# Chunk 0's path through the first layer moved up by some nine steps, with the experts at step 77 and the units at step 317

## The chip, the cores and the metric

The kernel runs on one core of a Trainium2 chip, as one launch. The metric is the device time of that launch in microseconds (us). Matmuls run on PE (TensorE). DVE (VectorE), ACT (ScalarE) and POOL (GpSimd) do the elementwise work, SP (SyncE) issues every DMA. Each engine works through its own instruction list in order and waits at semaphores for the others.

## What is computed

A two-layer model on `x` of 4 sequences, 512 tokens and 128 channels (B, T, D). In each layer `x = x + s * silu(f)`, with `s` a mixer and `f` a feed-forward part, both fed with the layer norm of `x`.

```python
# layer 0, s: a recurrence over the 512 tokens
def step(state, inp):
    p_t, g_t = inp
    state = jnp.tanh(p_t + state)
    return (state, g_t * state)
# layer 0, f: attention over the 4 sequences of each token (16 heads of 8), then 8 experts
qkv = hn @ in_proj_w.T + in_proj_b
x1 = x + softmax(q k / sqrt(8), causal) v @ out_proj_w.T + out_proj_b
rp = softmax(layernorm(x1) @ router_w.T); topw, topi = top_k(rp, 2)
hmid = gelu(einsum('th,ehf->tef', hn2, w1))
y = einsum('tef,efh->th', hmid * gates[:, :, None], w2)
# layer 1, s: per token, attention among its own 16 heads of 64; f: a policy picks one of 8 experts
# per sequence from the last token, then out = hidden + 0.3 * (gelu(...) @ w2 @ Wo)
x = x + s * g
```

## The kernel before

The tokens are cut into 4 chunks (CH) of 128 tokens by 4 sequences. Layer 1 runs in 8 **units** of 256 rows.

The recurrence is the **chain**: 512 steps, and in each one DVE adds the last state to a column of a PSUM bank (`chain_sum`, L1763) and ACT takes the tanh (`chain_state`, L1204). DVE waits for ACT of the step before, ACT for DVE of the same step. All else that DVE and ACT do is written by Python generators ("streams"), which are drawn on between chain steps under a budget of estimated microseconds a step. DVE draws on `experts`, then `units`, `front`, `filler`, ACT on `gelus`, `units`, `front`, in this order of rank. A stream holds itself back with `until(n)`: it emits nothing before chain step n. So the tables of step numbers at the top of the file (`XNT_STEP`, `QK_STEP`, `HEADS_STEP`, `ATT_EXP_STEP`, `ATTT_STEP`, `H2T_STEP`, `MOE_STEP`, `UNIT_STEP` and others) fix the place of each instruction in the lists of DVE and ACT. Nothing of it is decided at run time: an instruction that stands behind step n waits for its semaphore there, and holds up the chain step behind it on its engine.

PE and POOL have no steps. Their lists are written out by hand and paced by semaphores alone.

**The front** is layer 0 without the experts. For each chunk c: norm of x and its transpose (`turn_xn`, copied by ACT as `xnT`), input of the chain (`proj_px`), q, k and v (`heads` on PE L655, read by DVE at L1347), products q k (POOL L490), scores (DVE `att_scores`), exp (ACT), probabilities (DVE `att_probs`), products with v (POOL L500 to L509), their transpose (`sum_att`, PE L663, copied by ACT as `attT`), output projection (`proj`, PE L649), sum and statistics (DVE `attention_sum`, from L1388), deviation (POOL L458), norm to `z_tok` (DVE L1262), transpose (`turn_h2`, copied by ACT as `h2T`, L1017), router (PE L649) and choice of experts (DVE `logits`, `choose`, from L1400). The results of PE for the front pass through two PSUM banks in turn, in the order of the list `FRONT`; a use waits until the use two places ahead of it has been read.

**The experts.** 32 rounds (4 chunks by 8 experts): `hidden` on PE (L708), GELU on ACT (L1106, from step 86 + 7 i, and 14 more for i of 16 and above), `mix_out` on PE (L718), and the gated sum on DVE (L1564). Work of the front for later chunks stands between rounds on PE.

**The units** of layer 1. For unit u: q and k (PE L811, copied at L1118 and L1584), v (PE L831, L1631), block scores (PE L860, DVE L1600), softmax (`centre`, ACT exp, `probs` from L1615), a spreading of the probabilities on POOL (L583), transposes (PE L875, ACT L1142), values (PE L889, ACT L1133), output projection (`attention_out`, PE L900, DVE L1638). Unit 0 starts at step 326 and each unit has 42 steps: `unit_step(u, n)` is 356 + 42 u + n.

Two places tie the units to the chain. In unit 1 chunk 2's states are used, in unit 3 those of chunk 3: DVE's stream of unit 3 reads

```python
if u == STATE_UNIT[1]:
    yield from until(T)
    yield from gated_state(3)
    yield from prep_state(3)
```

so that it stops until step 511 is done, and PE stands behind it: `turn_state(3)` waits for `gated_state(3)` ahead of `scores(4, ...)` and `attention_out(3)`. `gated_state` is L1298 and `prep_state` begins at L1313.

Of the kernel before, what the change touches and what calls it, by code (L numbers as in the profile page):

```python
# [30 lines left out]
B, T, D = 4, 512, 128  # L31
# [20 lines left out]
         + [("qkv", 1, b) for b in range(B)] + [("xnT", 2), ("att", 0), ("proj", 0), ("xnT", 3),  # L52
            ("h2T", 0), ("router", 0), ("att", 1), ("proj", 1)] + [("qkv", 2, b) for b in range(B)]
# [7 lines left out]
XNT_STEP = (0, 25, 48, 64)  # L61
QK_STEP = 27
QK_STEP_1 = 55
HEADS_STEP = (15, 44)
ATT_EXP_STEP = (33, 62, 158, 159)
ATTT_STEP = (56, 92, 180, 190)
H2T_STEP = (77, 131, 207, 238)
GATE_STEP = 250
ROUTER_EXP_STEP = 84
MOE_STEP = 86  # L70
# [7 lines left out]
UNIT_STEP = 326  # L78
GATED_STEP = (253, 261, 386)
STATE_STEP = (277, 304)  # L80
# [5 lines left out]
Z_TANH_STEP = (276, 280, 302, 350)  # L86
PREP_STEP = (266, 270, 322, 370)
# [34 lines left out]
def build(nc, ins, out):  # L122
    with ExitStack() as ctx:
# [312 lines left out]
        def _(gp):  # L436
# [19 lines left out]
            def deviation(ln, c):  # L456
                gp.wait_ge(var_ready[ln][c], 1)
                nc.gpsimd.tensor_tensor(rstd[:, ln, c, :], var[:, ln, c, :], exps[:], ALU.pow).then_inc(rstd_ready[ln][c], 1)  # L458

            def norm(ln, c, src, dst):  # L460

                gp.wait_ge(rstd_ready[ln][c], 1)
                for b in range(B):
                    ins_ = nc.gpsimd.tensor_scalar(dst[:, c, b, :], src[:, c, b, :], mv[:, ln, c, b, 0:1],
                                                   rstd[:, ln, c, b:b + 1], ALU.subtract, ALU.mult)
                ins_.then_inc(normed[ln][c], 1)
# [65 lines left out]
            deviation(0, 3)  # L532
            norm(0, 3, x_tok, xn_tok)
            deviation(1, 0)
            second_norm(2)
            plus_bias(1)
            second_norm(3)
            pv_products(1)
# [81 lines left out]
        def _(pe):  # L620
# [12 lines left out]
            def turn_xn(c):  # L633
                pe.wait_ge(normed[0][c], 1)
                turn(fill(("xnT", c)), xn_tok[:, c]).then_inc(front_ready, 1)
# [61 lines left out]
            turn_xn(3)  # L697
            turn_h2(0)
            router(0)

# [38 lines left out]
            sum_att(1)  # L739
            for i in range(CH * E):  # L740
# [3 lines left out]
                if i == 0:  # L744
                    proj(1)
                if i == 1:
                    heads(2, (0, 1))
# [250 lines left out]
        def _(act):  # L998
# [55 lines left out]
            def front():  # L1054
# [9 lines left out]
                yield from att_exp(1)  # L1064
                yield from until(XNT_STEP[3])
                yield from copy(("xnT", 3), xnT)
                yield from until(H2T_STEP[0])
                yield from copy(("h2T", 0), h2T, cols0[:, 4:5], cols0[:, 3:4])
# [150 lines left out]
        def _(dve):  # L1219
# [254 lines left out]
            def filler():  # L1474
                yield from norm0(1)
                yield from norm0(2)
                yield from until(20)
                yield from norm(0, 1, x_tok, xn_tok)
                yield from norm0(3)

            def front():

                yield from until(3)
# [19 lines left out]
                yield from until(slot[0] + 2)  # L1503
                yield from att_probs(1)
                yield from norm(1, 0, x1, z_tok)
# [42 lines left out]
                yield from until(GATED_STEP[2])  # L1548
                yield from gated_state(2)
# [145 lines left out]
            def units():  # L1695
# [10 lines left out]
                for u in range(UNITS):  # L1706
                    if u + 1 < UNITS:
                        for n in range(4):
                            yield from until(unit_step(u, 2 * n + 2))
                            yield from v_copy(u + 1, n)  # L1710
                        if u == XN2_UNIT[1]:
                            yield from evac_xn2T(3)
                        yield from until(unit_step(u, 10))
                        yield from k_copy(u + 1, 0)
                    if u + 1 < UNITS:
# [133 lines left out]
```

## Time and profile before

| | |
|---|---|
| median of 3 runs | 461.01 us (460.64 to 467.68) |
| the profiled execution, its own time | 463.25 us |
| its span, first to last instruction | 461.4 us |
| mean granted TensorE clock | 0.937 of full speed |
| busy: PE, DVE, ACT, POOL | 373.9, 289.7, 223.9, 170.0 us |
| chain of work that ended last, by engine | PE 34%, DVE 25%, "issue" 17%, POOL 12%, ACT 9% |

The page of the profile gives the busy time of each engine, the span in 40 slices, the chain of work that ended last and the costliest groups. The times of single instructions below come from the timeline of one engine: start and length in us, engine, line, what it writes and reads, its shape and count, and in brackets how long the engine had been idle before it and what ended that. Rows of consecutive equal instructions are merged.

### The profile page before, as it was taken

The page shows a single profiled execution, that of the slowest core. Times are in us where ns is not written, and L with a number is a line of the kernel's source. Part 1 is how long each engine was busy: PE and PEld are TensorE (multiplying, and loading weights), DVE is VectorE, ACT ScalarE, POOL GpSimd, SP SyncE. Part 2 cuts the span into 40 slices and gives each one's busy share as a digit, 9 for nine tenths or more (in the row PEclk, how much of TensorE's full clock was granted, in tenths as well). Part 3 has the DMA queues.
Part 4 walks back from the last instruction along what each step waited for, and adds up shares of the span by engine and source line. Part 5 has one row for each costly group of instructions (what it writes and reads, how often), then busy time and mean ns, then how long its engine had stood idle before and what let it go on. Part 6 is the DMA issues. An engine that isn't in the chain of part 4 may idle for free.

```text
span 461.4 us, 13351 instructions
## 1 busy us (share of the span) xinstructions
PE 373.9 (81%) x5268; PEld 275.5 (60%) x5268; DVE 289.7 (63%) x1125; ACT 223.9 (49%) x908; POOL 170.0 (37%) x222
## 2 busy tenths in 40 slices
PE   2654389997886999999868589886988979998965
PEld 1222257664665576677538468676776864686855
DVE  2685857867657668667767668583566623845381
ACT  1233474456744666555546338374280624460712
POOL 4089760333821835035302403433034510060631
PEclk9957569999899999999998899998899999999999
DMA  7910000000000000000036804334062490064631
GB/s 213 395 56 1 0 2 0 0 3 0 1 1 2 0 2 1 1 1 1 3 92 127 147 4 119 70 92 97 2 142 46 101 178 0 2 138 73 144 78 37
DMA packets 44050, 27.38 MB, mean 59 GB/s; under 512 B 35411, under 2 KB 40532, under 8 KB 43476
## 3 DMA queue, kind: packets, MB, share of 16 engines
q1 hardware_dynamic: 43988, 26.54, 24.2%
q8 instruction: 41, 0.67, 0.6%
q14 instruction: 21, 0.17, 0.1%
HBM read 17.09 MB, written 9.44 MB: 58 GB/s over the span
## 4 chain that ended last, share of the span: by engine, by line
PE 34%; DVE 25%; issue 17%; POOL 12%; ACT 9%; DMA 2%; DVEq 0%; SPq 0%; ACTq 0%; POOLq 0%
PE bank L718 7%; PE bank L708 7%; DVE bank L1763 6%; PE bank L900 5%; PE bank L811 4%; ACT state L1204 4%; POOL sums_words L583 4%; DVE x L1564 3%; POOL heads_words L500 2%; PE bank L655 2%; DVE xn_tok L1631 2%; PE bank L860 2%; DVE x L1288 2%; DVE heads_words L1584 2%; DMA v_by_token<-xn_tok 1%
## 5 line engine op out<-in xcount | busy, mean ns | idle before, releaser
L1204 ACT ACTIVATE state<-bank 128x4 f32<-128x4 f32 x512 | 91.3, 178 | 145.1 <-DVE bank L1763 142.2
L1763 DVE TENSOR_TENSOR bank<-bank,state 128x4 f32<-128x4 f32 x511 | 85.7, 168 | 67.0 <-ACT state L1204 63.6
L583 POOL TENSOR_TENSOR sums_words<-sums_words,own_token 128x512 f32<-128x512 f32 x32 | 32.4, 1045 | 154.3 <-DVE sums_words L1621 154.3
L718 PEld LDWEIGHTS bank<-w,hg_words 128*128 128x128 f32 x512 | 63.3, 195 | 14.9 <-issue 14.3
L708 PE MATMUL bank<-hnT,w 128*128 128x512 f32 x128 | 66.4, 632 | 6.0 <-ACT hg_words L1106 5.7
L811 PE MATMUL bank<-xn2T,w_qkv 128*64 128x128 f32 x1024 | 61.7, 279 | 9.7 <-DVE xn_tok L1631 7.1
L811 PEld LDWEIGHTS bank<-xn2T,w_qkv 128*64 128x64 f32 x1024 | 57.0, 140 | 17.7 <-DVE xn_tok L1631 12.7
L718 PE MATMUL bank<-w,hg_words 128*128 128x128 f32 x512 | 63.8, 279 | 0.4 <-ACT hg_words L1106 0.4
L1106 ACT ACTIVATE hg_words<-bank 128x256 f32<-128x256 f32 x128 | 48.2, 382 | 10.2 <-PE bank L708 9.7
L1118 ACT ACTIVATE heads_words<-bank,bqk 128x128 f32<-128x128 f32 x128 | 40.4, 367 | 12.1 <-PE bank L811 12.1
L900 PE MATMUL bank<-w_out,z_tok 64*64 64x128 f32 x1024 | 33.6, 286 | 11.1 <-ACT z_tok L1133 6.1
L1564 DVE SCALAR_TENSOR_TENSOR x<-bank,gates,x 128x128 f32<-128x128 f32 x128 | 41.9, 351 | 0.0
L708 PEld LDWEIGHTS bank<-hnT,w 128*128 128x128 f32 x128 | 23.2, 202 | 30.9 <-ACT hg_words L1106 17.7
L458 POOL TENSOR_TENSOR rstd<-var,exps 128x4 f32<-128x4 f32 x12 | 12.3, 1024 | 73.3 <-DVE var L1237 73.3
L900 PEld LDWEIGHTS bank<-w_out,z_tok 64*64 64x64 f32 x1024 | 30.9, 143 | 12.7 <-ACT z_tok L1133 6.7
L1600 DVE TENSOR_REDUCE sums_words<-bank 128x128 f32<-128x512 f32 x32 | 21.1, 685 | 24.1 <-PE bank L860 24.1
L831 PE MATMUL bank<-w_qkv,xn2T 128*128 128x512 f32 x64 | 29.9, 606 | 0.8 <-DVE sums_words L1600 0.8
L515 POOL TENSOR_TENSOR ex<-base_e,ex 128x32 f32<-128x32 f32 x3 | 16.3, 5443 | 31.0 <-DVE ex L1419 31.0
L1584 DVE TENSOR_TENSOR heads_words<-bank,early_words 128x512 f32<-128x512 f32 x32 | 22.0, 686 | 5.8 <-PE bank L811 5.2
L860 PE MATMUL bank<-heads_words 64*64 64x64 f32 x1024 | 20.4, 224 | 4.4 <-issue 4.4
L860 PEld LDWEIGHTS bank<-heads_words 64*64 64x64 f32 x1024 | 20.1, 140 | 5.8 <-issue 5.1
L1631 DVE TENSOR_TENSOR xn_tok<-bank,bv_row 128x512 f32<-128x512 f32 x32 | 21.0, 683 | 2.0 <-DMA v_by_token<-xn_tok 2.0
(152 smaller groups left out, 547.7 us busy)
## 6 DMA issues: line engine op xcount, KB each, us to landing
v_by_token<-xn_tok SPq DMA_DIRECT2D x16, 512.0 KB, 5.1
w<-v_by_token SPq DMA_DIRECT2D x64, 128.0 KB, 3.7
w<-in_w SPq DMA_DIRECT2D x2, 1024.0 KB, 8.4
w_qkv<-in_w_qkv SPq DMA_DIRECT2D x1, 1536.0 KB
ew<-in_experts SPq DMA_DIRECT2D x4, 257.5 KB, 3.5
x_tok<-in_x SPq DMA_DIRECT2D x4, 256.0 KB, 3.0
w_out<-in_w_out SPq DMA_DIRECT2D x1, 1024.0 KB
out_x<-hnT SPq DMA_DIRECT2D x8, 128.0 KB, 3.1
```

The source lines that it names most:

```text
L583: nc.gpsimd.tensor_tensor(pex[:, j, r].rearrange("p n (a g t) -> p (n a g) t", a=2, t=TB), sc1[:, j, r].rearrange("p n g -> p (n g)").unsq ...
L708: pe.matmul(bank[1 + n % 2][:], w1[:, (e * F + f * P):(e * F + (f + 1) * P)], h2T[:, c].rearrange("p b t -> p (b t)"), start=True, stop=Tr ...
L718: mm = pe.matmul(bank[3 + i % 2][:, b * D:(b + 1) * D], hg[:, (FT * i + f) % 4, b * P:(b + 1) * P], w2[:, e, f, :], start=(f == 0 and b == ...
L811: mm = pe.matmul(RING[use % 4][j * HD1:(j + 1) * HD1, n * P:(n + 1) * P], w_qkv[:, part, h * HD1:(h + 1) * HD1], xc(u, j), start=(n == 0), ...
L860: mm = pe.matmul(S[r][j][c * COLS:(c + 1) * COLS, cols], qT[rows, i, :], kT[rows, i, :], start=False, stop=(n == 3 and top == 1), skip_gro ...
L900: mm = pe.matmul(PR[j][top * 64:(top + 1) * 64, 0:D], onT[rows, h, top * 64:(top + 1) * 64], w_out[rows, h, :], start=(h == 0), stop=(h == ...
L1106: o = nc.scalar.activation(hg[:, n % 4, cols], bank[1 + n % 2][:, cols], ACT.Gelu)
L1118: q = nc.scalar.activation(qT[:, :, h * TB:(h + 1) * TB], RING[2 * quad % 4][:, n * P:(n + 1) * P].rearrange("p (i t) -> p i t", t=TB), AC ...
L1204: nc.scalar.activation(state[:, t // P, :, t % P], PX[t // P % 2][:].rearrange("p (b t) -> p b t", b=B)[:, :, t % P], ACT.Tanh).then_inc(c ...
L1564: ins_ = nc.vector.scalar_tensor_tensor(out=x1[:, c, b, :], in0=bank[3 + i % 2][:, b * D:(b + 1) * D], scalar=gates[:, c * B + b, e:e + 1] ...
L1584: nc.vector.tensor_tensor(kT[:, :, hs].rearrange("p i (h t) -> p h i t", t=TB), RING[(2 * quad + 1) % 4][:].rearrange("p (h i t) -> p h i ...
L1763: nc.vector.tensor_tensor(now, now, prev, ALU.add).then_inc(chain_sum, 1)
```

## The change

Nothing is added or taken out: the same instructions are issued, in another order. The steps of chunk 0's and chunk 1's readers in the front go down by 5 to 10, except `XNT_STEP[3]`, which goes up from 64 to 72. The experts start at step 77 in place of 86, and every step that follows them (router, later chunks, gates, units) goes down by 9; `GATED_STEP[2]` stays at 386. Beside the numbers:

- PE: `turn_xn(3)` stands behind `router(0)` in place of ahead of `turn_h2(0)`, and `FRONT` is changed to fit. `sum_att(1)` stands behind `mix_out(0)` in place of behind `hidden(0)`, `proj(1)` behind `mix_out(1)`.
- POOL: `deviation(1, 0)` comes ahead of `norm(0, 3)`, and `pv_products(1)` ahead of `plus_bias(1)` and both `second_norm`.
- DVE: `norm(1, 0)` comes ahead of `att_probs(1)`. `gated_state(2)` moves from the end of the stream `front` into unit 1, behind `k_copy(2, 0)`.

SP's list is the same.

```diff
-         + [("qkv", 1, b) for b in range(B)] + [("xnT", 2), ("att", 0), ("proj", 0), ("xnT", 3),
-            ("h2T", 0), ("router", 0), ("att", 1), ("proj", 1)] + [("qkv", 2, b) for b in range(B)]
+         + [("qkv", 1, b) for b in range(B)] + [("xnT", 2), ("att", 0), ("proj", 0),
+            ("h2T", 0), ("router", 0), ("xnT", 3), ("att", 1), ("proj", 1)] + [("qkv", 2, b) for b in range(B)]
...
-XNT_STEP = (0, 25, 48, 64)
-QK_STEP = 27
-QK_STEP_1 = 55
-HEADS_STEP = (15, 44)
...
-H2T_STEP = (77, 131, 207, 238)
...
-MOE_STEP = 86
+XNT_STEP = (0, 22, 40, 72)
+QK_STEP = 20
+QK_STEP_1 = 50
+HEADS_STEP = (7, 34)
...
+H2T_STEP = (68, 122, 198, 229)
...
+MOE_STEP = 77
...
-UNIT_STEP = 326
-GATED_STEP = (253, 261, 386)
+UNIT_STEP = 317
+GATED_STEP = (244, 252, 386)
...
             deviation(0, 3)
+            deviation(1, 0)
             norm(0, 3, x_tok, xn_tok)
-            deviation(1, 0)
+            pv_products(1)
+            plus_bias(1)
             second_norm(2)
-            plus_bias(1)
             second_norm(3)
-            pv_products(1)
...
             proj(0)
-            turn_xn(3)
             turn_h2(0)
             router(0)
+            turn_xn(3)
...
             hidden(0)
-            sum_att(1)
             for i in range(CH * E):
                 if i + 1 < CH * E and i + 1 != 2 * E:
                     hidden(i + 1)
                 mix_out(i)
                 if i == 0:
+                    sum_att(1)
+                if i == 1:
                     proj(1)
-                if i == 1:
                     heads(2, (0, 1))
...
                 yield from until(slot[0] + 2)
+                yield from norm(1, 0, x1, z_tok)
                 yield from att_probs(1)
-                yield from norm(1, 0, x1, z_tok)
...
-                yield from until(GATED_STEP[2])
-                yield from gated_state(2)
...
                         yield from k_copy(u + 1, 0)
+                        if u == STATE_UNIT[0]:
+                            yield from until(GATED_STEP[2])
+                            yield from gated_state(2)
```

What this does to the lists is shown at three places. In the rows below L1763 (L1764 after the change) is DVE's part of a chain step and L1204 is ACT's; the lines of `units` on DVE carry numbers lower by 2 after the change.

ACT, from the exp of chunk 1's scores (L1024) to the first table load for GELU, before: `xnT` of chunk 3 (L1016) is copied 12 steps ahead of `h2T` of chunk 0 (L1017).

```order
L1024 ACTIVATE early_words<-early_words 128x256
L1204 ACTIVATE state<-bank 128x4 x2
L1016 COPY xnT<-bank 128x256
L1204 ACTIVATE state<-bank 128x4
L1016 COPY xnT<-bank 128x256
L1204 ACTIVATE state<-bank 128x4 x12
L1017 ACTIVATE hnT<-bank,cols 128x256
L1204 ACTIVATE state<-bank 128x4
L1017 ACTIVATE hnT<-bank,cols 128x256
L1204 ACTIVATE state<-bank 128x4 x6
L1032 ACTIVATE ex<-ex 128x32
```

The same place on ACT now.

```order
L1024 ACTIVATE early_words<-early_words 128x256
L1204 ACTIVATE state<-bank 128x4 x12
L1017 ACTIVATE hnT<-bank,cols 128x256
L1204 ACTIVATE state<-bank 128x4
L1017 ACTIVATE hnT<-bank,cols 128x256
L1204 ACTIVATE state<-bank 128x4 x3
L1016 COPY xnT<-bank 128x256
L1204 ACTIVATE state<-bank 128x4
L1016 COPY xnT<-bank 128x256
L1204 ACTIVATE state<-bank 128x4 x3
L1032 ACTIVATE ex<-ex 128x32
```

The two copies of `xnT` have moved behind those of `h2T`, four steps ahead of the router's exp.

DVE in unit 1, from the copy of unit 2's first k (L1584, now L1582) to the second softmax operation, before.

```order
L1584 TENSOR_TENSOR heads_words<-bank,early_words 128x4x32x4
L1763 TENSOR_TENSOR bank<-bank,state 128x4 x2
L1615 TENSOR_REDUCE m<-sums_words 128x32
L1763 TENSOR_TENSOR bank<-bank,state 128x4 x2
L1618 RECIPROCAL m<-m 128x32
```

The same place on DVE now.

```order
L1582 TENSOR_TENSOR heads_words<-bank,early_words 128x4x32x4
L1764 TENSOR_TENSOR bank<-bank,state 128x4 x2
L1298 SCALAR_TENSOR_TENSOR heads_words<-heads_words,state 128x256
L1764 TENSOR_TENSOR bank<-bank,state 128x4
L1298 SCALAR_TENSOR_TENSOR heads_words<-heads_words,state 128x256
L1764 TENSOR_TENSOR bank<-bank,state 128x4
L1613 TENSOR_REDUCE m<-sums_words 128x32
```

The two operations of `gated_state(2)` now stand between the copy and the softmax of unit 1.

DVE at the end of the chain, from the last copy of unit 4's k to `gated_state(3)` (L1298), before.

```order
L1584 TENSOR_TENSOR heads_words<-bank,early_words 128x4x32x4
L1763 TENSOR_TENSOR bank<-bank,state 128x4
L1584 TENSOR_TENSOR heads_words<-bank,early_words 128x4x32x4
L1763 TENSOR_TENSOR bank<-bank,state 128x4 x9
L1298 SCALAR_TENSOR_TENSOR heads_words<-heads_words,state 128x256 x2
```

The same place on DVE now.

```order
L1582 TENSOR_TENSOR heads_words<-bank,early_words 128x4x32x4
L1764 TENSOR_TENSOR bank<-bank,state 128x4
L1582 TENSOR_TENSOR heads_words<-bank,early_words 128x4x32x4
L1764 TENSOR_TENSOR bank<-bank,state 128x4 x18
L1298 SCALAR_TENSOR_TENSOR heads_words<-heads_words,state 128x256 x2
```

Between unit 3's last copy and `gated_state(3)` there are 18 chain steps in place of 9.

## Rows read from the trace of the kernel before

**Rows 1.** Stretches: us, busy us (x) of PE, PEld, DVE, ACT, POOL, PEclk, DMA
```profile
14.00:62.00 48.00, 23.62 (x60) 12.70 (x59) 35.30 (x162) 18.44 (x98) 34.33 (x59) 0.65 0.23 90
62.00:217.00 155.00, 142.28 (x750) 97.99 (x749) 108.84 (x536) 89.85 (x401) 61.22 (x69) 0.97 0.00 1
```

**Rows 2.** Line L1204, the chain's tanh, in five stretches: count, ns, first and last start
```profile
L1204 ACT ACTIVATE state<-bank x87: 160/178/185, 13.8 to 62.6; 128x4 f32<-128x4 f32 x87
L1204 ACT ACTIVATE state<-bank x240: 159/178/194, 62.6 to 217.1; 128x4 f32<-128x4 f32 x120
L1204 ACT ACTIVATE state<-bank x9: 177/178/213, 340.4 to 344.2; 128x4 f32<-128x4 f32 x9
...
L1204 ACT ACTIVATE state<-bank x8: 177/178/178, 13.8 to 17.0; 128x4 f32<-128x4 f32 x8
L1204 ACT ACTIVATE state<-bank x7: 177/178/178, 42.2 to 44.7; 128x4 f32<-128x4 f32 x7
```

**Rows 3.** Timeline of DVE around the end of the chain, 344 to 354 us
```profile
344.53 0.76 DVE L1298 SCALAR_TENSOR_TENSOR heads_words<-heads_words,state 128x256 f32<-128x256 f32 x2 [0.31 <-ACT state L1204]
...
353.08 0.49 DVE L1638 TENSOR_TENSOR hnT<-bank,rows 128x128 f32<-128x128 f32 x2 [2.79 <-PE bank L900]
```

**Rows 4.** Timeline of PE, 255 to 346 us: a long idle time, and the chain's end
```profile
255.53 1.16 PE L889 MATMUL bank<-sums_words,w 64*64 64x64 f32 x64
260.15 1.80 PE L889 MATMUL bank<-heads_words,w 64*64 64x64 f32 x64 [3.46 <-ACT heads_words L1142]
...
345.35 0.65 PE L630 MATMUL bank<-ident,heads_words 128*128 128x128 f32 x4 [0.20 <-DVE heads_words L1298]
346.17 1.10 PE L860 MATMUL bank<-heads_words 64*64 64x64 f32 x64
```

**Rows 5.** Timeline of DVE, 20 to 61 us, the front of chunk 0
```profile
20.23 0.62 DVE L1347 SCALAR_TENSOR_TENSOR heads_words<-bank,again,early_words 128x384 f32<-128x384 f32 x1
...
49.08 0.42 DVE L1388 TENSOR_TENSOR x<-bank,sums_words 128x256 f32<-128x256 f32 x1 [0.50 <-PE bank L649]
...
55.28 1.29 DVE L1262 TENSOR_SCALAR z_tok<-x,mv,rstd 128x128 f32<-128x128 f32 x1
60.83 0.19 DVE L1400 COPY lg<-bank 128x32 f32<-128x32 f32 x1
```

**Rows 6.** Timeline of POOL, 24 to 57 us
```profile
24.10 3.35 POOL L490 TENSOR_TENSOR heads_words<-heads_words 128x128 f32<-128x128 f32 x4 [6.33 <-DVE heads_words L1347]
...
35.23 3.69 POOL L500 TENSOR_TENSOR heads_words<-early_words,heads_words 128x128 f32<-128x128 f32 x10 [0.43 <-DVE early_words L1379]
...
41.82 3.31 POOL L490 TENSOR_TENSOR heads_words<-heads_words 128x128 f32<-128x128 f32 x4 [0.32 <-DVE heads_words L1347]
...
46.22 3.13 POOL L464 TENSOR_SCALAR xn_tok<-x_tok,mv,rstd 128x128 f32<-128x128 f32 x4
52.06 1.03 POOL L458 TENSOR_TENSOR rstd<-var,exps 128x4 f32<-128x4 f32 x1 [2.71 <-DVE var L1237]
...
55.24 1.26 POOL L520 TENSOR_TENSOR sums_words<-xn_tok,early_words 128x512 f32<-128x512 f32 x1
```

**Rows 7.** Timeline of PE, 56 to 77 us: into the experts
```profile
56.63 1.12 PE L630 MATMUL bank<-ident,z_tok 128*128 128x128 f32 x4 [6.11 <-DVE z_tok L1262]
58.92 1.87 PE L649 MATMUL bank<-w_router,hnT 128*128 128x8 f32 x8 [1.17 <-ACT hnT L1017]
...
64.81 1.12 PE L663 MATMUL bank<-ident,heads_words 128*128 128x128 f32 x4 [0.40 <-POOL heads_words L509]
...
74.99 1.88 PE L708 MATMUL bank<-hnT,w 128*128 128x512 f32 x4
```

**Rows 8.** Timeline of ACT, 64 to 65 us: the end of the first GELU
```profile
64.47 0.39 ACT L1106 ACTIVATE hg_words<-bank 128x256 f32<-128x256 f32 x1
```

**Rows 9.** Timeline of DVE, 277 to 291 us: unit 1
```profile
278.85 0.68 DVE L1615 TENSOR_REDUCE m<-sums_words 128x32 f32<-128x512 f32 x1
...
290.39 0.69 DVE L1600 TENSOR_REDUCE sums_words<-bank 128x128 f32<-128x512 f32 x1 [1.33 <-PE bank L860]
```

More of the change, by code:

```diff
@@ L59 @@
 FRONT_BANKS = 2
-XNT_STEP = (0, 25, 48, 64)
-QK_STEP = 27
-QK_STEP_1 = 55
-HEADS_STEP = (15, 44)
-ATT_EXP_STEP = (33, 62, 158, 159)
-ATTT_STEP = (56, 92, 180, 190)
-H2T_STEP = (77, 131, 207, 238)
-GATE_STEP = 250
-ROUTER_EXP_STEP = 84
-MOE_STEP = 86
+XNT_STEP = (0, 22, 40, 72)
+QK_STEP = 20
+QK_STEP_1 = 50
+HEADS_STEP = (7, 34)
+ATT_EXP_STEP = (26, 56, 149, 150)
+ATTT_STEP = (48, 88, 171, 181)
+H2T_STEP = (68, 122, 198, 229)
+GATE_STEP = 241
+ROUTER_EXP_STEP = 76
+MOE_STEP = 77
 MOE_PERIOD = 7
@@ L77 @@
 ACT_FREE_US = 0.4
-UNIT_STEP = 326
-GATED_STEP = (253, 261, 386)
-STATE_STEP = (277, 304)
+UNIT_STEP = 317
+GATED_STEP = (244, 252, 386)
+STATE_STEP = (268, 295)
 UNIT_STEPS = 42
@@ L85 @@
 FFN_UNIT = 4
-Z_TANH_STEP = (276, 280, 302, 350)
-PREP_STEP = (266, 270, 322, 370)
+Z_TANH_STEP = (267, 271, 293, 341)
+PREP_STEP = (257, 261, 313, 361)
 def moe_step(i):
@@ L1064, in front @@
                 yield from att_exp(1)
+                yield from until(H2T_STEP[0])
+                yield from copy(("h2T", 0), h2T, cols0[:, 4:5], cols0[:, 3:4])
                 yield from until(XNT_STEP[3])
                 yield from copy(("xnT", 3), xnT)
-                yield from until(H2T_STEP[0])
-                yield from copy(("h2T", 0), h2T, cols0[:, 4:5], cols0[:, 3:4])
                 yield from until(ROUTER_EXP_STEP)
@@ L1476, in filler @@
                 yield from norm0(2)
-                yield from until(20)
+                yield from until(15)
                 yield from norm(0, 1, x_tok, xn_tok)
@@ L1481, in front @@
             def front():
-                yield from until(3)
+                yield from until(2)
                 dve.wait_ge(front_ready, FRONT_AT[("bias", 0)] + 1)
```

## The prediction

> **What bounds the kernel now.** I read the page first: no engine is busy over 81% of the span, and the chain of work that ended last passes from engine to engine, so each stretch needs its own reading. The table by stretches gives it [rows 1]. From 14 to 62 us, the front, PE is busy 23.6 of 48 us at a granted clock of 0.65, and DVE 35.3: results wait here for readers that stand at a fixed step. From 62 to 217 us, the experts, PE is busy 142.3 of 155 us (92%): it is the bound, and what starts it earlier is worth something only if PE then finds work without holes.
>
> Then I counted the chain's steps, by its tanh [rows 2]. A step with nothing beside it takes (44.7 - 42.2) / 6 = 0.417 us. The first 86 take 48.8 us, 0.57 each; the next 239, up to 217 us, take 0.65 each, stretched by what stands between them and by waits. The last eight intervals take 3.8 us, 0.48 each.
>
> Last I looked at what hangs on step 511. Its tanh starts at 344.2 us; `gated_state(3)` on DVE follows at 344.53 [rows 3], and at 345.35 PE transposes the result, released by that very operation, with unit 4's block scores and `attention_out(3)` queued behind it [rows 4]. DVE later waits 2.79 us for `attention_out(3)` [rows 3]. So the time is (time of step 511) + 117 us, and in the 117 us the change moves nothing. The question becomes: when does step 511 end?
>
> **The sum.** From the first expert's steps on, the lists of DVE and ACT are the old ones with nine chain steps fewer ahead of them, up to small shifts in chunk 1's readers, `gated_state(2)` and the end. If the experts start at the same time as before, the chain is nine steps behind, and has to run them at the end, where DVE has 18 steps in place of 9 ahead of `gated_state(3)`. So four terms: when the experts start, `gated_state(2)`, the nine steps, and what the longer wait does to PE.
>
> *Start of the experts*, followed through chunk 0. Step 7 stood at 17.0 us [rows 2]; with the w_in and bias operations one step sooner ahead of it I take 17.2, and DVE's reads of `heads(0)` begin there in place of 20.23 (that wait was the step's: ACT's rows show bare steps until then) [rows 5]. POOL's products q k follow 3.9 us after the first read: 24.10 becomes 21.15 [rows 6]. From there to the products with v POOL took 11.13 us, nearly all its own work (0.43 idle) [rows 6]; with the scores now read at step 20, not held back, I take 11.4: 35.23 becomes 32.6. From there to the end of chunk 1's products q k it is 9.9 us (45.13 - 35.23) [rows 6]: 42.5. DVE's scores of chunk 1 began when these ended; now they begin at step 50, which comes twelve bare steps (5.0 us) after chunk 1's heads are read at about 38.2: 43.2, a gain of only 1.9. Their 3.4 us end at 46.6; the sum with the projection then waited 0.50 for PE to 49.08 [rows 5], now it need not, so it starts at 46.7, 2.4 earlier. POOL's deviation goes from 52.06 to 49.7 and ends at 50.7 [rows 6].
>
> Now DVE norms chunk 0 at once, where `att_probs(1)` stood first. But POOL now norms chunk 3 of x in the same moment, 3.13 us in four pieces [rows 6]. Before, the one norm on DVE that met a long POOL instruction (L520, 55.24 to 56.50) took 1.29 us, to just behind POOL's end, where alone it takes 0.34, one chain step each [rows 5, 6]. Without such a meeting the four norms end at 50.8 + 1.65 = 52.45, in turns with POOL at 53.95. I take 53.95, by the nearest row, against 56.57 before: 2.6 earlier.
>
> The page "SBUF — State Buffer" of the Trainium skill, section "Who interferes with whom", says that DVE's fast `tensor_scalar` and any GpSimd instruction exclude each other for a whole instruction, whichever began first going ahead. POOL's norm stands right behind its own deviation and would mostly be first. By the rule the four end at about 53.95, without it at 52.45, and the prediction would be 1.5 us lower. No row shows two such norms meeting: the trace's POOL instruction was a sum of two operands.
>
> From the norm's end to the router's end took 4.22 us (56.57 to 60.79) [rows 5, 7]: now 58.2. But `turn_xn(3)`, 1.12 us at this clock [rows 7], follows the router, and ACT is to copy it at step 72, which I put at 57.1: ACT stands until 59.3, and the chain with it, 2.2 us. Three steps later, at about 60.4, DVE reads the router's logits (60.83 before), and from there to the end of the first GELU, table load included, it was 4.03 us [rows 5, 8]: 64.4 against 64.86. Of 2.6 us gained, 2.1 are given back at that copy. PE then has the same work as before up to `hidden(3)`: it ran without holes from 64.81 to 74.99 [rows 7]; now it starts some 0.45 us sooner, with a hole of about 0.25 for the second GELU at step 80. **Term 1: -0.2 us**, from -1.7 (no meeting with POOL) to +1.2 (a low clock that lasts longer).
>
> *`gated_state(2)`*: its two operations stood where DVE then waited for PE; now they stand ahead of unit 1's softmax (278.85) [rows 9], on which POOL, PE and the block scores at 290.39 wait in turn. Two steps of 0.42 + 0.25 us: up to 1.3. DVE's 1.33 us of waiting there [rows 9] does not hide it, since PE comes later too; ACT's copies, held to steps, may. **Term 2: +0.8**, from 0 to 1.3.
>
> *The nine steps.* 9 times 0.48 [rows 2], with four ACT copies of unit 3 among them as there were copies among the old nine. **Term 3: +4.3**, from 3.8 (bare) to 5.0.
>
> *PE's wait.* PE now stands idle some 4.5 us ahead of `turn_state(3)`. After 3.46 us idle in unit 0, a group of 64 took 1.80 where 1.16 is usual [rows 4]: the granted clock had fallen. The transposes and block scores behind the wait (0.65 and 1.10 us) [rows 4] would take 55% more. **Term 4: +1.0**, from 0 to 1.8.
>
> Together +5.9 us. The profiled execution took 463.25 us (span 461.4), 2.2 above the median of 461.01; it would become 469.1, and the median **466.9 us**.
>
> **Rivals.**
> - *Not slower: the chain, not PE, paces the experts.* Then the front's nine steps are saved at their old 0.57 each, 5.1 us, and the experts keep the lead: 461.0 - 5.1 + 0.8 + 4.3 + 1.0 = 462.0. It is below 461 once the first GELU ends before 58.8. For it: the 0.65 us a step there. Against it: PE's 92%, and the copy at step 72, which puts the steps behind PE's `turn_xn(3)` however early they are. 0.15.
> - *The end is not bound to step 511*, and the nine steps are hidden: 461.0 - 0.2 + 0.8 = 461.6. Against it: PE's release by L1298 [rows 4]. 0.06.
> - *Slower by over 2%: PE keeps its low clock into the experts.* PE does less ahead of them (idle from about 45 to 54 us), and has a hole ahead of `hidden(1)`. The four groups up to `mix_out(1)`, some 7.6 us, would take twice as long at worst; from +3.4 in term 1 on the time is over 470.3. For it: 0.65 in the front [rows 1]. Against: PE is busy without a break from the transposes on, as before. 0.10.
>
> **How the numbers follow.** My forecast, the four terms within their bounds, is 463 to 470 with 0.69. The first two rivals lie at 460 to 462.5, the third at 470.3 to 473. To leave out no more than 0.2 the range goes from 461.5 to 470.3. A measurement of this kernel tells about 2% (9.2 us) from no change: faster by that needs 451.8, which no case gives (0.02 for what I don't see); slower needs 470.2 (0.11); within it 0.87.
>
> **What would show it.** Right: the first GELU's end near 64.4; ACT idle some 2 us ahead of the copy of `xnT` 3; DVE's norms of chunk 0 at 0.8 us each; the last round of experts within 1.5 us of its old time; 18 chain steps in about 8 us with nothing of DVE beside them; `gated_state(3)` at about 349.5. Wrong: a first GELU before 60 us with the experts' end as early; or PE at unit 4's scores before `gated_state(3)`.

## The result, and the profile after

| | median, us | runs | profiled execution, us (span) |
|---|---|---|---|
| before | 460.95 (457.03 to 469.23) | 10 | 463.25 (461.4) |
| after | 468.36 (464.31 to 472.22) | 10 | 464.01 (462.2) |

The ratio is 1.0171, with a 95% interval of 1.0129 to 1.0212: the change costs 7.4 us by the medians, where 5.9 were forecast, and 468.36 lies in the range. That it is slower is clear; whether by more or less than 2% is not. The ratios, here and below, leave out executions more than 1.5% above the fastest of their kernel: two after the change, and in the run without the last nine steps three of 929 us and one of 562. The two profiled executions differ by 0.8 us only, and nothing could be read from their ends: the one of before is above its median, that of after at the foot of its own spread. So before was traced again, in an execution of 458.97 us (span 457.2), and that trace is the one to compare with: it lies 2.0 us below its median, as that of after lies 4.4 below its own. The spans then differ by 5.0 us.

Where the 5.0 us come from is seen in the chain. Here is line L1204, the chain's tanh, in two stretches of the second trace of before (count, ns, first and last start):

```profile
L1204 ACT ACTIVATE state<-bank x327: 158/177/195, 14.5 to 218.6; 128x4 f32<-128x4 f32 x164
L1204 ACT ACTIVATE state<-bank x9: 177/178/214, 336.5 to 340.4; 128x4 f32<-128x4 f32 x9
```

and of after, up to the same place of the units, and then what stands in place of the last nine and behind them:

```profile
L1204 ACT ACTIVATE state<-bank x318: 158/177/187, 14.0 to 216.8; 128x4 f32<-128x4 f32 x159
...
L1204 ACT ACTIVATE state<-bank x9: 177/179/214, 337.1 to 341.0; 128x4 f32<-128x4 f32 x9
...
L1204 ACT ACTIVATE state<-bank x10: 177/178/215, 341.0 to 346.2; 128x4 f32<-128x4 f32 x10
```

At the units' start after is 1.84 us ahead (218.62 and 216.78 us; the first trace of before has 217.47), of which 0.55 is its earlier first step. It is 0.6 us behind where before ends its chain (340.41 and 341.02), and 5.8 behind at its own end (346.23). Between lie three things, from the starts of single steps: 1.47 us lost at 243 to 248 us (from -1.84 to -0.37), in a stretch of low clock (half of full speed, 243.0 to 246.4); 0.9 us in unit 1, where `gated_state(2)` stands now (from -0.22 to +0.68); and 5.2 us for nine steps more. The first is not the change's: one of two traces of before and one of two of after have that low clock.

The stretches of [rows 1] in after:

```profile
14.00:62.00 48.00, 25.72 (x63) 13.16 (x62) 36.58 (x167) 19.42 (x96) 33.75 (x59) 0.72 0.23 90
62.00:217.00 155.00, 141.14 (x753) 97.48 (x753) 106.07 (x526) 87.91 (x396) 62.02 (x69) 0.97 0.00 1
```

PE fits three matmuls more into either stretch: little of nine steps saved. The front, in the timeline of after with all engines together, where DVE norms chunk 0 beside POOL's norm of chunk 3:

```profile
49.68 2.35 POOL L464 TENSOR_SCALAR xn_tok<-x_tok,mv,rstd 128x128 f32<-128x128 f32 x3
49.72 0.48 DVE L1262 TENSOR_SCALAR z_tok<-x,mv,rstd 128x128 f32<-128x128 f32 x1 [0.58 <-POOL rstd L458]
...
51.01 0.34 DVE L1262 TENSOR_SCALAR z_tok<-x,mv,rstd 128x128 f32<-128x128 f32 x1
```

PE from there into the experts:

```profile
51.41 1.11 PE L630 MATMUL bank<-ident,z_tok 128*128 128x128 f32 x4 [6.72 <-DVE z_tok L1262]
...
55.42 1.09 PE L630 MATMUL bank<-ident,xn_tok 128*128 128x128 f32 x4
56.31 3.06 PE L708 MATMUL bank<-hnT,w 128*128 128x512 f32 x4
61.80 3.54 PE L708 MATMUL bank<-hnT,w 128*128 128x512 f32 x4 [2.43 <-ACT hg_words L1106]
...
67.10 0.60 PE L663 MATMUL bank<-ident,heads_words 128*128 128x128 f32 x4
...
73.76 1.88 PE L708 MATMUL bank<-hnT,w 128*128 128x512 f32 x4
```

ACT's copy of `xnT` 3, the first GELU and the copy of the attention sum:

```profile
56.55 0.37 ACT L1016 COPY xnT<-bank 128x256 f32<-128x256 f32 x1 [2.01 <-PE bank L630]
...
61.36 0.39 ACT L1106 ACTIVATE hg_words<-bank 128x256 f32<-128x256 f32 x1
...
67.73 0.37 ACT L1016 COPY heads_words<-bank 128x256 f32<-128x256 f32 x1 [1.48 <-PE bank L663]
```

The transposes of `z_tok` come 5.2 us earlier than in [rows 7], the first GELU ends at 61.75, 3.1 us earlier than in [rows 8]; but `hidden(1)` stands 2.43 us behind that GELU, takes 3.54 us where 1.88 is usual at full clock (the granted clock is low from 62.1 to 65.5), ACT then waits 1.48 us for PE's L663, and `hidden(3)` starts only 1.2 us earlier than in [rows 7].

At the end, PE in the second trace of before:

```profile
341.50 0.66 PE L630 MATMUL bank<-ident,heads_words 128*128 128x128 f32 x4 [0.20 <-DVE heads_words L1298]
...
342.33 1.10 PE L860 MATMUL bank<-heads_words 64*64 64x64 f32 x64
...
345.57 2.73 PE L900 MATMUL bank<-w_out,z_tok 64*64 64x128 f32 x91 [1.05 <-issue]
...
348.26 1.54 PE L860 MATMUL bank<-heads_words 64*64 64x64 f32 x64
```

and in after:

```profile
342.91 0.57 PE L889 MATMUL bank<-heads_words,w 64*64 64x64 f32 x21 [1.25 <-issue]
347.32 1.12 PE L630 MATMUL bank<-ident,heads_words 128*128 128x128 f32 x4 [3.84 <-DVE heads_words L1298]
...
348.80 1.92 PE L860 MATMUL bank<-heads_words 64*64 64x64 f32 x64
350.50 4.50 PE L900 MATMUL bank<-w_out,z_tok 64*64 64x128 f32 x128
...
355.06 1.10 PE L860 MATMUL bank<-heads_words 64*64 64x64 f32 x64
```

PE stands idle 3.84 us ahead of `turn_state(3)` (4.49 in the second trace of after, which lacks the halt of 1.25 us before it) and runs the work behind it at the low clock: from the transposes to the next block scores it is 7.74 us (347.32 to 355.06) where before had 6.76, its halt of 1.05 us included.

### The profile page after: what moved, and what is told of

It is laid out like the page before. It is cut to its first block, busy times and chain, and to the rows that moved or that the text cites. A ratio compares the mean times of both kernels' runs of the same rounds, so it can differ in the third digit from the quotient of the medians.

```text
span 462.2 us, 13350 instructions
## 1 busy us (share of the span) xinstructions
PE 374.6 (81%) x5268; PEld 275.1 (60%) x5268; DVE 286.9 (62%) x1125; ACT 223.2 (48%) x908; POOL 169.3 (37%) x222
## 4 chain that ended last, share of the span: by engine, by line
PE 36%; DVE 25%; issue 17%; ACT 10%; POOL 8%; DMA 2%; SPq 1%; DVEq 0%; ACTq 0%; POOLq 0%
PE bank L708 7%; PE bank L718 7%; DVE bank L1764 6%; PE bank L900 4%; ACT state L1204 4%; PE bank L811 4%; POOL sums_words L583 4%; PE bank L655 3%; DVE x L1562 3%; PE bank L860 2%; DVE xn_tok L1629 2%; DVE x L1288 2%; PE bank L630 2%; DVE heads_words L1582 2%; POOL heads_words L500 2%
## 5 line engine op out<-in xcount | busy, mean ns | idle before, releaser
L1204 ACT ACTIVATE state<-bank 128x4 f32<-128x4 f32 x512 | 91.3, 178 | 139.5 <-DVE bank L1764 136.7
L1764 DVE TENSOR_TENSOR bank<-bank,state 128x4 f32<-128x4 f32 x511 | 85.8, 168 | 73.2 <-ACT state L1204 69.7
L718 PE MATMUL bank<-w,hg_words 128*128 128x128 f32 x512 | 62.6, 275 | 0.4 <-ACT hg_words L1106 0.4
L1582 DVE TENSOR_TENSOR heads_words<-bank,early_words 128x512 f32<-128x512 f32 x32 | 22.0, 686 | 5.8 <-PE bank L811 5.2
```

The source lines that it names most:

```text
L718: mm = pe.matmul(bank[3 + i % 2][:, b * D:(b + 1) * D], hg[:, (FT * i + f) % 4, b * P:(b + 1) * P], w2[:, e, f, :], start=(f == 0 and b == ...
L1204: nc.scalar.activation(state[:, t // P, :, t % P], PX[t // P % 2][:].rearrange("p (b t) -> p b t", b=B)[:, :, t % P], ACT.Tanh).then_inc(c ...
L1582: nc.vector.tensor_tensor(kT[:, :, hs].rearrange("p i (h t) -> p h i t", t=TB), RING[(2 * quad + 1) % 4][:].rearrange("p (h i t) -> p h i ...
L1764: nc.vector.tensor_tensor(now, now, prev, ALU.add).then_inc(chain_sum, 1)
```

## The experiments

The ratios are to the kernel before in the same call. First, **after again**:

> The changed kernel itself, once more, so that the other runs of this call can be compared with it on one chip. If the first measurement holds, 1.013 to 1.021 of the kernel before. If the smaller ratios of the runs with one part taken back (1.005 for gated_state(2), 1.010 for sum_att(1), 1.009 without the last nine chain steps) came from the other chip alone, about 1.010 here.

467.33 us, 1.0154 [1.0097, 1.0212] (span of the trace 462.8): the loss is there in this call too. The foot of the interval leaves room for about 1.010, so the lower ratios of some single runs may in part be their call's. In this trace the last nine steps have no halt among them and take 4.29 us.

**Before again**, the source of the second trace above:

> The kernel before once more, for a second trace of it. Theory: the first trace of before holds a stretch that its common execution does not have, PE's halt of 1.26 us without a releaser at 316.98 and the low clock from 318.4 to 325, worth some 3 to 4 us; without it step 511 ends near 341 to 342 and the span is 457 to 459 us, 4 to 5 us under the trace of the change. Rival: the halt and the low clock are always there; step 511 ends at 344 again, the span is 461 to 462, and the 7 us between the medians do not lie where the two traces differ.

458.97 us, span 457.2, step 511 at 340.41 us: the theory, within 0.6 us. The first trace's halt and low clock belong to that execution and not to the kernel, and had hidden the loss. They are no rarity: a halt at the same matmul (number 2489 of PE's) stands in seven of the other twelve traces.

**PE's place ahead of `turn_state(3)`.** Unit 4's scores and `attention_out(3)` first:

```diff
-                if u == STATE_UNIT[1]:
-                    turn_state(3)
...
+                if u == STATE_UNIT[1]:
+                    turn_state(3)
```

> The changed kernel, with one call moved on PE: turn_state(3) stands behind unit 4's block scores and attention_out(3), no longer ahead of them. Chain and DVE are untouched. Theory 1 (the nine chain steps at the end cost their time because PE stands idle behind turn_state(3), 3.84 us in the profile of the changed kernel, and then runs at its low clock): PE does some 7 us of work in that wait, DVE's waits of 2.36 and 0.73 us behind it go, and the time falls by 3 to 5 us, from 468.4 to about 464. Theory 2 (the loss is in the middle: gated_state(2) in unit 1 and slower experts): the time stays within 1 us. Theory 3 (the chain itself is late, whatever PE does): it falls by at most 1 us, and gated_state(3) starts as late as before.

472.93 us, 1.0206 [1.0125, 1.0287]: not faster, and none of the three theories. PE in its trace:

```profile
357.20 0.66 PE L630 MATMUL bank<-ident,heads_words 128*128 128x128 f32 x4
361.60 3.78 PE L831 MATMUL bank<-w_qkv,xn2T 128*128 128x512 f32 x4 [3.75 <-DVE sums_words L1598]
```

The idle time only moved. DVE's list holds `prep_state(3)`, which needs those transposes, ahead of the block scores, and `project_v(5)` waits for DVE there.

**`gated_state(2)` as DVE's last work of unit 0:**

```diff
-                        if u == STATE_UNIT[0]:
-                            yield from until(GATED_STEP[2])
-                            yield from gated_state(2)
...
+                            if u == STATE_UNIT[0] - 1:
+                                yield from until(GATED_STEP[2])
+                                yield from gated_state(2)
```

> The changed kernel, with gated_state(2) moved on DVE from unit 1 (ahead of its softmax) to step 386, behind the output of unit 0, where DVE waits for PE's block scores anyway. Theory 1: the softmax of unit 1 comes up to 1.3 us earlier, and the time falls by 0.8 to 1.5 us. Theory 2 (the delay is the main loss): it falls by 3 us or more. Theory 3 (the delay is hidden by the fixed steps of ACT): no change.

465.11 us, 1.0050 [1.0013, 1.0087]. By this ratio the place in unit 1 costs some 5 us, as in theory 2. The traces show less: from step 398 to step 421 (numbers of before) the chain takes 13.15 us in both traces of before, 14.05 in all eight with `gated_state(2)` in unit 1, and 13.58 in the four with it taken back. So the move costs 0.9 us, and this run gives half of that back. Where the rest of the ratio comes from no trace shows, and the run below that takes it back together with another does not repeat it.

**`sum_att(1)` back behind `hidden(0)`:**

```diff
             hidden(0)
+            sum_att(1)
...
-                if i == 0:
-                    sum_att(1)
```

> The changed kernel, with sum_att(1) on PE back behind hidden(0), ahead of hidden(1), as in the kernel before. In the profile of the changed kernel PE is idle for 2.43 us ahead of hidden(1), then works at its low clock until 65.5 us, and ACT waits 1.48 us for sum_att(1) at the copy behind it. Theory 1 (the experts' early start of 3.1 us is lost again through this hole): the hole shrinks to under 2 us, the experts run some 1 us earlier, and since the chain's end follows them the time falls by 0.5 to 1.5 us. Theory 2 (PE has slack there): no change. Theory 3 (the order of the change was the better one, since the probabilities of chunk 1 come late): the time rises by 0.5 us or more.

466.02 us, 1.0099 [1.0057, 1.0140]. PE in its trace:

```profile
60.28 0.66 PE L663 MATMUL bank<-ident,heads_words 128*128 128x128 f32 x4 [0.23 <-POOL heads_words L509]
61.93 1.12 PE L708 MATMUL bank<-hnT,w 128*128 128x512 f32 x2 [0.99 <-ACT hg_words L1105]
```

The hole is 0.99 us in place of 2.43, and the clock does not fall behind it. From the chain's first step to the units' start it is 200.65 us (14.81 to 215.46) where after has 202.79 and the second trace of before 204.08. The lead does not reach the chain's end in this trace: step 511 starts at 348.10 us, where after has 346.23. The median fell by more than theory 1 had, but the interval meets that of after.

**The last nine chain steps left out** (the states that they would give are zeros, so this part is not computed):

```diff
-            for t in range(T):
+            for t in range(T - 9):
```

> The changed kernel without the last nine steps of the chain: the states of the last nine tokens of each sequence are left out, and hold zeros. All else, PE's idle place included, is as in the changed kernel, so DVE has 9 chain steps ahead of gated_state(3), as the kernel before has. Theory 1 (nine more steps at the end are the price of the change): the time falls by 4 to 6 us, to the time before within 2 us. Theory 2 (the loss is in the middle): it falls by less than 2 us, as unit 4 then waits for PE instead.

467.73 us, 1.0088 [1.0041, 1.0134]: with the 1.015 to 1.017 of after, the nine steps, with PE's wait for them, are worth 3 to 4 us. That is about half of the loss and lies between the two theories, and the intervals still meet. In its trace PE no longer stands idle ahead of `turn_state(3)`:

```profile
349.51 0.66 PE L631 MATMUL bank<-ident,heads_words 128*128 128x128 f32 x4
```

But the end is not earlier in this one execution: its last step, 502, starts at 346.56 us, as late as step 511 in after, since its units took 5.7 us longer up to there, at a granted clock of 0.93 from 217 to 341 us (0.97 in after), and PE's halts come to 13.6 us in it where after has 9.3.

**Both taken back together**, `gated_state(2)` and `sum_att(1)`:

> The changed kernel with gated_state(2) ahead of unit 1's k copy as DVE's last work of unit 0, and with sum_att(1) back behind hidden(0) on PE. Theory: two losses in two places that add up, the wait of unit 1's softmax for gated_state(2) and PE's hole of 2.43 us ahead of hidden(1) with the low clock behind it. Each alone gave 1.005 and 1.010 where the change gave 1.017, so both give 0.998, 462.5 us where the kernel before takes 463.3; the first round of experts keeps a lead of some 2 us at the units' start. Rival: what one gives is the same slack that the other gives, since DVE and ACT in unit 0 are held to chain steps: 1.004 to 1.006.

465.49 us, 1.0093 [1.0050, 1.0136], outside both theories: as much as `sum_att(1)` back gave alone, and more time than `gated_state(2)` back alone. The sum does not come out in the median. Its trace has a span of 459.5 us and the lead at the units' start (200.54 us from the first step), but the whole idle time ahead of `turn_state(3)` too:

```profile
343.77 1.12 PE L630 MATMUL bank<-ident,heads_words 128*128 128x128 f32 x4 [4.50 <-DVE heads_words L1297]
```

**The nine steps elsewhere.** First in the pause between the two halves of the experts (`MOE_PAUSE` 23, and all later step numbers nine higher):

> The changed kernel with the nine steps put into the pause between the two halves of the experts (23 steps long, not 14), and every step number behind it nine higher, so the end is as in the kernel before: nine chain steps ahead of gated_state(3), not eighteen. First half of the experts as in the change. Theory: PE is the bound in the experts and the nine steps run under it, hidden: the units start at about 217 us still, the end is 4 to 5 us earlier than in the change, PE has no idle stretch ahead of turn_state(3), 1.007 of the kernel before. Rival: the lists of ACT and DVE keep the pace, each expert's readers then stand nine steps later and PE waits for them: the units start 4 to 5 us later and the time is that of the change, 1.017.

476.16 us, 1.0374 [1.0307, 1.0442]: worse than either theory. PE in its trace:

```profile
128.00 1.11 PE L663 MATMUL bank<-ident,heads_words 128*128 128x128 f32 x4 [9.64 <-POOL heads_words L509]
```

The readers of chunk 2's attention are held to steps too. Nine steps later they start POOL's products later, and PE, in its fixed order, stands 9.64 us at `sum_att(2)` with all experts behind it. Then, on the kernel with both parts taken back, ahead of the units:

```diff
-UNIT_STEP = 317
+UNIT_STEP = 326
```

> The run with gated_state(2) and sum_att(1) taken back, and the units from step 326 again, as in the kernel before: the nine chain steps run between the experts and the units and not ahead of gated_state(3). Theory: nine steps with little beside them are paid wherever PE's work hangs on a step, some 4 us. PE's first unit then starts 3 to 4 us later than in the run without this (it was at step 317, 214.9 us), step 511 ends at the same time within 1.5 us, PE's idle place ahead of turn_state(3) falls from 3.8 us to under 1, and the time stays 1.005 to 1.013 of the kernel before. Rival: PE and POOL have work of their own at the experts' end that covers the nine steps; the units start under 1.5 us later, the end comes 3 to 4 us earlier, 0.998 to 1.002.

464.67 us, 1.0066 [1.0028, 1.0104], the theory's ratio and not the rival's. PE in its trace, at the units' start and at the chain's end:

```profile
225.87 4.48 PE L810 MATMUL bank<-xn2T,w_qkv 128*64 128x128 f32 x40 [5.86 <-ACT heads_words L1117]
...
350.31 0.66 PE L630 MATMUL bank<-ident,heads_words 128*128 128x128 f32 x4
```

It waits 5.86 us for ACT's first copy of the units where it waited 1.67, and not at all ahead of `turn_state(3)`. So the steps are paid at either place. One mark of the theory is missed: step 511 starts at 348.27 us, 5.6 later than in the run without this, in an execution of 468.0 us that lies above its median.

**What DVE's norm pays for.** POOL's `plus_bias(1)`, a sum of two operands, ahead of `norm(0,3)`:

```diff
+            plus_bias(1)
             norm(0, 3, x_tok, xn_tok)
             pv_products(1)
-            plus_bias(1)
```

> The changed kernel with POOL's plus_bias(1), a sum of two operands, moved ahead of norm(0,3), so that it runs just when DVE norms chunk 0. It asks what DVE's norm pays for: in the changed kernel the four took 0.48, 0.36, 0.37 and 0.34 us beside POOL's norm, a tensor_scalar; in the kernel before the one that met plus_bias(0 or 1) took 1.29. Theory: it is POOL's instruction with two tensor operands that holds DVE up. Then the first of the four, at about 49.7 us, takes 0.9 to 1.3 us, and the transposes of z_tok and the first GELU come 0.5 to 0.9 us later (GELU's end 62.3 to 62.7). Rival: the 1.29 us had another cause; then the four stay at 0.34 to 0.48 and the first GELU ends at 61.7 to 61.9. The whole time within 1 us of the changed kernel's by both.

The theory, in the first norm's time and in the first GELU's end (62.31 us); the transposes come 0.4 us later, where 0.5 to 0.9 were said. DVE and POOL in its trace:

```profile
49.26 1.28 DVE L1262 TENSOR_SCALAR z_tok<-x,mv,rstd 128x128 f32<-128x128 f32 x1 [0.58 <-POOL rstd L458]
50.53 0.43 DVE L1262 TENSOR_SCALAR z_tok<-x,mv,rstd 128x128 f32<-128x128 f32 x1
50.95 0.36 DVE L1262 TENSOR_SCALAR z_tok<-x,mv,rstd 128x128 f32<-128x128 f32 x1
```

```profile
49.20 1.26 POOL L520 TENSOR_TENSOR sums_words<-xn_tok,early_words 128x512 f32<-128x512 f32 x1
50.44 3.12 POOL L464 TENSOR_SCALAR xn_tok<-x_tok,mv,rstd 128x128 f32<-128x128 f32 x4
```

The whole time, though, is 475.44 us, 1.0327 [1.0239, 1.0415], in both of its timed runs, 8 us more than after in the same call, where neither theory had more than one. Its units start 1.1 us later than in after. What came on top lies in the main among the units; the stretch from 217 to 341 us, of after and then of this run (columns as in [rows 1]):

```profile
217.00:341.00 124.00, 100.54 (x2149) 79.82 (x2150) 83.02 (x294) 66.83 (x299) 34.18 (x27) 0.97 0.38 82
```

```profile
217.00:341.00 124.00, 100.51 (x1987) 80.92 (x1987) 77.99 (x276) 59.38 (x268) 31.24 (x24) 0.90 0.36 70
```

As busy, at a granted clock of 0.90 and not 0.97, PE got through 162 matmuls less. Why the clock was lower here is open.

**PE's halts without a releaser**, such as those of 1.05 and 1.25 us above:

```diff
+            for _ in range(256):
+                pe.wait_ge(ident_zero, 1)
             pe.wait_ge(consts, 13)
```

> The changed kernel with 256 further waits on a semaphore that is long up, put ahead of PE's first work, where PE stands idle: 128 more instructions in PE's program, nothing else. It asks what PE's halts without a releaser are. In all ten traces they fall on the same few instructions, 127 or a multiple of 127 matmuls apart (numbers 1090, 2998, 3634, 4265, 4774, 4902 of PE's matmuls), each 1.3 to 1.8 us behind the landing of a 16 KB packet of the instruction queue. Theory: PE stands still because the next block of its program has not come, and the block comes late where DMA packets of data are under way. Then with 128 instructions more (64 matmuls with their weight loads) each halt moves to a matmul 64 earlier, at 1026, 2934, 3570, 4201, 4710 or 4838, or is gone where PE is slow there, and none stays at the old numbers. Rival: the halts belong to the operation at hand (its banks or operands); they stay at the old numbers. The time: by the theory anything from 6 us less to 4 us more than the changed kernel's 467, as the moved halts meet the transfers or not; by the rival the same within 1.5 us.

The halts moved by 64 matmuls. In this trace they stand at 1917, 3570, 3698, 3825, 4201, 4329, 4838 and 4966. Six of these are an old number less 63 or 64, the other two (3825 and 4966) stand 127 and 128 behind one of the six, and none is at an old number. After, and then this run, at unit 4:

```profile
372.93 0.91 PE L860 MATMUL bank<-heads_words 64*64 64x64 f32 x49
375.19 0.40 PE L860 MATMUL bank<-heads_words 64*64 64x64 f32 x12 [1.35 <-issue]
```

```profile
377.14 0.33 PE L891 MATMUL bank<-heads_words,w 64*64 64x64 f32 x3 [0.70 <-issue]
377.40 0.34 PE L914 MATMUL bank<-w_p,a 128*1 128x8 f32 x8
377.68 0.41 PE L853 MATMUL bank<-masks 64*64 64x512 bf16 x4
377.92 1.10 PE L862 MATMUL bank<-heads_words 64*64 64x64 f32 x64
```

Where after halts behind 49 block scores, this run runs all 64 through, and halts 3 + 8 + 4 + 49 = 64 matmuls ahead of that place. The time, 471.84 us or 1.0286 [1.0225, 1.0346], holds a start later by 7.2 us, since the waits took longer than PE's idle time there (first tanh at 21.16 us). Less these it is 464.7; that the moved halts cost less is not settled by that.

**A table load less.** On the kernel with both parts taken back, the two exponentials of chunks 2 and 3 on following steps:

```diff
-ATT_EXP_STEP = (26, 56, 149, 150)
+ATT_EXP_STEP = (26, 56, 152, 152)
```

> The run with gated_state(2) and sum_att(1) taken back, and besides ACT's att_exp(2) and att_exp(3) on following steps (152 and 153) with no GELU between them, so that ACT loads two tables in place of four. In every trace PE's longest hole among the experts stands there, 2.74 us at 114 to 116 us (behind a GELU), with 1.47 behind it. Theory: PE is the bound among the experts, and a hole less of 2.5 us there comes out at the units' start: 2 us earlier than without the pairing, and 0.995 to 1.003 of the kernel before where the run without the pairing had 1.009. Rival: the lead is lost at the router's logits of chunk 1 or by DVE's attention sums, which now come later; the units start as before, 1.009.

471.68 us, 1.0218 [1.0162, 1.0273], worse than either theory. PE in its trace:

```profile
123.57 1.11 PE L663 MATMUL bank<-ident,heads_words 128*128 128x128 f32 x4 [3.58 <-POOL heads_words L509]
```

The hole of 2.74 us shrank to 1.53, and a longer one came: chunk 2's exponential stands three steps later, POOL's products too, and PE waits 3.58 us at `sum_att(2)`, with the low clock behind it (0.78 from 125 to 135 us). None of the versions is faster than the kernel before.

## Why the prediction came out as it did

**Term 1, the start of the experts: -0.2 forecast, -0.9 (first trace of before) to -1.3 (second) measured from the chain's first step.** Two of its steps failed, with opposite signs.

*"I take 53.95, by the nearest row"*: the four norms were to go in turns with POOL's norm at 0.8 us each. They took 0.34 to 0.48 and ended at 51.35. The nearest row had a POOL instruction of another kind beside it, a sum of two operands, and the run with `plus_bias(1)` there shows that it is this instruction that holds DVE, and POOL's norm does not: 1.28 us to POOL's end, and 0.36 to 0.43 beside POOL's norm, in one trace. By the Trainium skill, page "SBUF — State Buffer", section "Who interferes with whom", DVE's two-port `tensor_scalar` and a GpSimd instruction block each other for a whole instruction; the rows agree for POOL's sum of two operands and differ for POOL's norm, and the measurement decides.

*"With a hole of about 0.25 for the second GELU"*: it was 2.43 us, and the clock fell behind it. `hidden(1)` waits for the first GELU, and `sum_att(1)`, which had stood in that gap, was now queued behind it. The order of PE's list showed that. The run with `sum_att(1)` back is 2.1 us earlier at the units' start: so PE does pace the experts, as the forecast had it against the first rival, and this hole took most of what the faster norms had given. The step between the two was right: ACT stood 2.01 us ahead of the copy of `xnT` 3, where 2.2 were forecast, and 2.1 of the front's gain went there (5.2 at the transposes, 3.1 at the GELU, which ended at 61.75 us where 64.4 were said). That the term still came out within 1.1 us is luck, as the two errors nearly cancelled.

**Term 2, `gated_state(2)`: +0.8 forecast, +0.9 measured against either trace of before.** Its two operations stand at 278.22 and 278.63 us on DVE, and unit 1's softmax right behind them at 279.22, where [rows 9] has 278.85:

```profile
278.22 0.42 DVE L1298 SCALAR_TENSOR_TENSOR heads_words<-heads_words,state 128x256 f32<-128x256 f32 x1
278.63 0.42 DVE L1298 SCALAR_TENSOR_TENSOR heads_words<-heads_words,state 128x256 f32<-128x256 f32 x1
279.22 0.68 DVE L1613 TENSOR_REDUCE m<-sums_words 128x32 f32<-128x512 f32 x1
```

**Term 3, the nine steps: +4.3 forecast.** 4.29 us in the second trace of after, 5.2 in the first, where PE's halt at 342.91 held an ACT copy and one step with it (1.46 us for that step). It is the largest term. Leaving the steps out, and PE's wait with them, gave back about half of the loss by the ratios. Moving them lost more in the pause (1.0374) and gave no clear gain ahead of the units (1.0066 beside 1.0093, intervals that meet).

**Term 4, PE's wait: +1.0 forecast, +0.98 from the transposes to the next block scores.** The idle time was 4.49 us in the second trace of after, where 4.5 was said, and 3.84 in the first, with the halt before it. But as a term of the sum it failed: from step 511 to the span's end the traces of after took 116.0 and 116.9 us, those of before 116.8 and 117.1, so +1.0 became -1.1 to +0.1. At the low clock PE ran the 128 matmuls behind the wait in 4.50 us without a halt. Such a halt stands there in the six traces in which PE does not wait ahead of `turn_state(3)`, and in none of the eight in which it does; that the slower pace spares it is argued from this and not shown. `gated_state(3)` came at 346.51, not near 349.5, as that figure was counted from a trace of before that ended its chain 3.8 us late.

Two rivals fell: the end hung on step 511 (347.32, released by DVE's L1298), and the lead was not kept by the chain. The third came in small: the low clock took `hidden(1)` from 1.88 to 3.54 us, but ended at 65.5 us.

The terms as measured add up to some 3 to 5 us, where 5.9 were forecast, and the medians lie 7.4 apart, so that the median came so near the forecast is in part luck. What the median execution loses beyond the terms is not accounted for. The record shows where executions differ most: from the units' start to step 511 of before, or to the step that stands in its place (502), the chain took 121.8 and 126.8 us in the two traces of before, 124.2 and 125.3 in those of after, 130.0 in the run without nine steps and 132.6 in that with `plus_bias(1)` moved. The granted clock from 217 to 341 us was 0.99, 0.94, 0.97, 0.97, 0.93 and 0.90 in the same order. One and the same kernel differs by 5 us there, which is why a ratio of one of these runs does not give the size of its edit.

## What to carry to other kernels

Where readers stand at fixed steps, taking steps out of the front saves only what the next bound engine can use; here PE could not, and the steps came back at the end, at full price. When work is moved in an engine's list, ask what it filled: `sum_att(1)` had covered a wait for a GELU. And take a second trace of the kernel before when its profiled execution is above the median: a disturbed stretch of 4 us hid a loss of 5.

## What the runs showed of the hardware

PE's program comes in blocks. The part of after's page on DMA queues (packets, MB, share):

```profile
q8 instruction: 41, 0.67, 0.6%
```

That is 41 packets of 16 KB for PE's 10,536 matmuls and weight loads, one for 257 of them. All halts stood at multiples of 127 matmuls from each other, to within 5, and 1.2 to 1.9 us behind the landing of such a packet. Among the units of after a packet starts at most 1.1 us after PE enters the block before, where no data is under way; ahead of the halt at 342.91 it started 4.67 us after, with some 1,190 data packets begun in between. The page "Advanced Engine Details and Errata" of the Trainium skill, section "ISA Cache", gives cache lines of 16 KB, 256 instructions each, and the packets agree. PE halts where it runs through a block quickly, as in the 64x64 groups (64 in 1.10 us, so 127 in 2.2), at some places with data under way and at one, 235.46 us in after, without: up to 2.7 us at a time, 8.7 to 9.6 us in the four traces of the two kernels.

POOL's sum of two tensor operands held DVE's `tensor_scalar` up to its own end (1.28 us for 0.36); POOL's norm, a `tensor_scalar` of 128x128, did not. The operation alone does not decide it: another `tensor_scalar` of POOL, of 128x2048, holds one of DVE's, of 128x128, to its own end in all 14 traces. In after:

```profile
173.19 5.38 POOL L554 TENSOR_SCALAR w_out<-w_out 128x2048 f32<-128x2048 f32 x1
...
177.09 1.56 DVE L1467 TENSOR_SCALAR rows<-rows 128x128 f32<-128x128 f32 x1
```

What sets POOL's norm apart from the two is open.
